# Biases of a routed transformer block, split into high and low parts during the input loads and fetched into two table rows through DRAM

### Which function is being tuned?

```python
x = L0_attn_a_x                                        # (8, 512, 256) f32
x = x + attn_a(layernorm(x))                           # xi = silu(x @ Win + bin_); scan with decay 0.9;
                                                       # y @ Wout + bout
x = x + ffn(layernorm(x))                              # softmax gate, top 2 of 8 experts,
                                                       # x @ We[e].T + be[e], weighted sum
x = x + attn_b(layernorm(x), ...)                      # qkvu = x @ Wqkvu.T + bqkvu; out @ Wout.T + bout
return x + ffn(layernorm(x))
```

### What does the change do?

The biases come as one array of 128 partitions x 24 elements. ScalarE and VectorE make its high and its low part before their first work on XH and XL. SyncE stores both to a DRAM array of two rows and loads the two rows of each table from there, ahead of the expert weights. GpSimd zeroes both tables before its first other work. `split_rows`, the two-partition copies of ScalarE and the constants `sel2` go.

```diff
-        be_raw = [tab[0:2, :, :].rearrange("p k l -> p (k l)") for tab in (cosT, sinT)]
...
-        rows_raw = XNR[0][0:2, :, :].rearrange("p t w -> p (t w)")[:, 0:ROWS_W]
+        BIAS_W = (NE * D + ROWS_W) // P
+        bias_raw, bias_hl = sb("bias_raw", [P, BIAS_W]), [sb(f"bias_hl{i}", [P, BIAS_W], F32R) for i in range(2)]
...
             sp.dma_start(wo_s[:], wo.rearrange("(k p) n -> p k n", p=P)).then_inc(ld_wo, 16)
+            bias_w = bias_both.rearrange("v (p c) -> v p c", p=P)
+            for v, ready in enumerate((bias_hi, bias_lo)):
+                sp.wait_ge(ready, 1)
+                sp.dma_start(bias_w[v, :, :], bias_hl[v][:, :].bitcast(F32)).then_inc(bias_out, 16)
+            sp.wait_ge(rows_zeroed, 2)
+            sp.wait_ge(bias_out, 32)
+            sp.dma_start(rows[0:2, :].bitcast(F32), bias_both[:, NE * D:]).then_inc(rows_in, 16)
+            sp.dma_start(be_rows[0:2, :].bitcast(F32), bias_both[:, 0:NE * D]).then_inc(be_in, 16)
             for e in range(NE):
...
             pe.wait_ge(ld_wout, 16)
-            pe.wait_ge(rows_done, 1)
-            pe.wait_ge(rows_hi, 2)
+            pe.wait_ge(rows_in, 16)
+            pe.wait_ge(ones_done, 1)
             pe.wait_ge(before_done, 1)
             a_body(0, 0, False, True, False, False)
...
-            pe.wait_ge(rows_done, 3)
+            pe.wait_ge(be_in, 16)
...
-            act.dma_start(rows_raw, rows2).then_inc(ld_rows, 16)
-            for h in range(2):
-                act.dma_start(be_raw[h], be2[:, h * NE * D // 2:(h + 1) * NE * D // 2]).then_inc(ld_be, 16)
+            act.dma_start(bias_raw[:, :], biases).then_inc(ld_bias, 16)
...
             act.wait_ge(ld_win, 16)
             act.activation(win_h[:], win_raw, ACT.Copy).then_inc(win_hi, 1)
+            act.wait_ge(ld_bias, 16)
+            act.activation(bias_hl[0][:, :], bias_raw[:, :], ACT.Copy).then_inc(bias_hi, 1)
             high_part(0, LN_A, None, 0)
             act.wait_ge(ld_par, 16)
             act.wait_ge(g_done, 1)
             inner(0)
             high_part(1, LN_A, a_win, MI)
-            act.wait_ge(ld_rows, 16)
-            act.wait_ge(rows_zeroed, 1)
-            act.activation(rows[0:2, :], rows_raw, ACT.Copy).then_inc(rows_hi, 1)
             act.wait_ge(fills_p, 2)
-            act.activation(ones2[:, :], ones_f[:, :], ACT.Copy).then_inc(rows_hi, 1)
+            act.activation(ones2[:, :], ones_f[:, :], ACT.Copy).then_inc(ones_done, 1)
             act.wait_ge(ld_con, 16)
             act.activation(before[:, :], con[:, slice(*CON["before"])], ACT.Copy).then_inc(before_done, 1)
...
-            act.wait_ge(ld_be, 32)
-            act.wait_ge(rows_zeroed, 2)
-            for h in range(2):
-                act.activation(be_rows[0:2, h * NE * D // 2:(h + 1) * NE * D // 2], be_raw[h], ACT.Copy).then_inc(rows_hi, 1)
             a_body(B - 1, 1, False, False, True, True, B // 2)
...
             pool.wait_ge(fills_p, 7)
+            pool.memset(rows[:, :].bitcast(F32), 0.0).then_inc(rows_zeroed, 1)
+            pool.memset(be_rows[:, :].bitcast(F32), 0.0).then_inc(rows_zeroed, 1)
             inv_std(0, LN_A)
-            pool.memset(rows[:, :].bitcast(F32), 0.0).then_inc(rows_zeroed, 1)
             inv_std(1, LN_A)
             inv_std(2, LN_A)
-            pool.memset(be_rows[:, :].bitcast(F32), 0.0).then_inc(rows_zeroed, 1)
...
             dve.wait_ge(win_hi, 1)
             dve.tensor_tensor(win_l[:], win_raw, win_h[:].bitcast(F32), ALU.subtract).then_inc(win_lo, 1)
+            dve.wait_ge(bias_hi, 1)
+            dve.tensor_tensor(bias_hl[1][:, :], bias_raw[:, :], bias_hl[0][:, :].bitcast(F32), ALU.subtract).then_inc(bias_lo, 1)
             low_part(0, LN_A)
...
-            def split_rows(n, high_count, whole_rows, raw):
-
-                dve.wait_ge(rows_hi, high_count)
-                dve.tensor_scalar(raw, raw, con[0:2, sel2:sel2 + 1], None, ALU.mult).then_inc(rows_a, 1)
-                dve.wait_ge(rows_a, n + 1)
-                dve.scalar_tensor_tensor(out=whole_rows, in0=whole_rows.bitcast(F32), scalar=con[0:2, sel2 + 1:sel2 + 2],
-                                         in1=raw, op0=ALU.mult, op1=ALU.add).then_inc(rows_done, 1)
-
             dve.wait_ge(ld_con, 16)
-            split_rows(0, 1, rows[0:2, :], rows_raw)
             dve.tensor_copy(NEXT[:, :], first_slot).then_inc(fills_v, 1)
...
             a_body(B - 2, 0, True, False, False, True, True)
-            for h in range(2):
-                split_rows(1 + h, 3 + h, be_rows[0:2, h * NE * D // 2:(h + 1) * NE * D // 2], be_raw[h])
             a_body(B - 1, 1, False, False, False, True, True)
...
-        "be2": np.stack([a["ffn_be"].reshape(-1)] * 2),
-        "rows2": np.stack([np.concatenate([bqkvu[D:3 * D], a["attn_a_bout"], a["attn_b_bout"]])] * 2),
+        "biases": np.concatenate([a["ffn_be"].reshape(-1), bqkvu[D:3 * D], a["attn_a_bout"], a["attn_b_bout"]]).reshape(P, -1),
...
+    bias_both = nc.dram_tensor("bias_both", (2, NE * D + ROWS_W), F32, kind="Internal").ap()
```

More of the change, by code:

```diff
@@ L74 @@
 CON, CON_W = columns(("ident", P), ("mask", P), ("pos", L), ("before", P), ("expert", NE), ("first", NE),
-                     ("place", B * T), ("tile", TILES), ("sel2", 2))
+                     ("place", B * T), ("tile", TILES))
 PAR, PAR_W = columns(("bin", MI), ("dp", MI), ("bp", MI * DS), ("cp", MI * DS), ("bq", KD), ("bu", KD), ("theta", KD),
@@ L87, in shape_constants @@
     c[:, slice(*CON["pos"])] = np.arange(L)[None, :]
-    c[0:2, slice(*CON["sel2"])] = [[0, 1], [1, -1]]
     c[:, slice(*CON["before"])] = np.triu(np.ones((P, P)), 1)
@@ L94, in shape_constants, with build @@
     return c
-def build(nc, x, consts, params, win, wout, wqkvu, wo, we, be2, rows2, slots, chosen, out):
+def build(nc, x, consts, params, win, wout, wqkvu, wo, we, biases, slots, chosen, bias_both, out):
     with ExitStack() as ctx:
@@ L109, in build @@
             con[:, slice(*CON[n])] for n in ("ident", "mask", "pos", "expert", "first", "place", "tile"))
-        sel2 = CON["sel2"][0]
         bin_s, dp_s, bq_s, bu_s, theta_s, lnw_s, lnb_s, bg_s, wg_s = (
@@ L202, in build @@
         ld_wq = [sem("ld_wq0"), sem("ld_wq1")]
-        ld_wo, ld_be, ld_rows = (sem("ld_" + n) for n in ("wo", "be", "rows"))
+        ld_wo, ld_bias = sem("ld_wo"), sem("ld_bias")
         ld_we = [sem("ld_we0"), sem("ld_we1")]
@@ L208, in build @@
             sem(n) for n in ("win_hi", "win_lo", "wq_hi", "wq_lo", "we_hi", "we_lo"))
-        rows_hi, rows_a, rows_done, bc_done, g_done = (sem(n) for n in ("rows_hi", "rows_a", "rows_done", "bc_done", "g_done"))
+        bias_hi, bias_lo, bias_out, rows_in, be_in, ones_done, bc_done, g_done = (
+            sem(n) for n in ("bias_hi", "bias_lo", "bias_out", "rows_in", "be_in", "ones_done", "bc_done", "g_done"))
         before_done = sem("before_done")
@@ L1648 @@
     slots = [nc.dram_tensor(f"slots{h}", ((NE * ROOM + NE) * P, ROW), F32, kind="Internal").ap() for h in range(2)]
+    bias_both = nc.dram_tensor("bias_both", (2, NE * D + ROWS_W), F32, kind="Internal").ap()
     chosen = [nc.dram_tensor(f"chosen{h}", (2 * HALF * L, D), F32, kind="Internal").ap() for h in range(2)]
-    build(nc, *args, slots, chosen, out)
+    build(nc, *args, slots, chosen, bias_both, out)
     r = run_bass_kernel_spmd(nc, [arrays], core_ids=[0])
```

### What does the profiler show before the change?

How to read it: one execution, slowest core, us unless ns; L and a number is a source line. 1 busy time by engine, 2 the same in 40 slices (tenths; PEclk the granted TensorE clock), 3 DMA queues, 4 the chain that set the end, 5 groups by cost and what they waited for, 6 DMA issues and landing times.

```text
span 752.3 us, 14410 instructions
## 1 busy us (share of the span) xinstructions
PE 598.0 (79%) x3728; PEld 534.0 (71%) x3729; DVE 498.9 (66%) x1712; ACT 256.8 (34%) x538; POOL 390.6 (52%) x399
## 2 busy tenths in 40 slices
PE   2789888896877587779999898998976789767840
PEld 2578777775877576667888787787965679767840
DVE  4799888888647475755776757676556645535545
ACT  2634333441334254443332313223130244424530
POOL 2132777666677777850223552524325176777760
PEclk9899999998799879989999999999988787979985
DMA  9240121131655568620312413101201265657969
GB/s 322 88 128 15 71 72 58 64 114 65 188 173 180 173 160 281 200 75 1 57 29 58 85 58 57 58 15 43 93 22 58 67 187 154 211 152 244 288 225 335
DMA packets 64843, 92.56 MB, mean 123 GB/s; under 512 B 9464, under 2 KB 49283, under 8 KB 64780
## 3 DMA queue, kind: packets, MB, share of 16 engines
q1 hardware_dynamic: 41392, 41.63, 19.2%
q0 software_dynamic: 18592, 40.18, 16.9%
q10 hardware_dynamic: 4796, 9.99, 4.3%
HBM read 47.34 MB, written 48.59 MB: 128 GB/s over the span
## 4 chain that ended last, share of the span: by engine, by line
PE 41%; DVE 14%; issue 12%; POOL 10%; DMA 10%; SPq 4%; ACT 3%; POOLq 0%; DVEq 0%; ACTq 0%
POOL slots L972 6%; DMA chosen<-work,DEST 5%; PE ps L641 5%; PE ps L402 4%; PE ps L423 4%; PE ps L266 3%; PE ps L268 3%; PE ps L267 3%; DMA work<-slots 3%; PE ps L501 3%; PE ps L488 3%; POOL chosen L1021 3%; PE ps L502 2%; PE ps L503 2%; DVE work L1145 2%
## 5 line engine op out<-in xcount | busy, mean ns | idle before, releaser
L972 POOL DMA_INDIRECT slots<-XNR,IDX x128 | 141.0, 1102 | 118.5 <-DVE IDX L1234 83.2
L1021 POOL DMA_INDIRECT chosen<-work,DEST x160 | 170.5, 1065 | 55.0 <-issue 36.6
L809 ACT ACTIVATE work<-ps,GW 128x256 f32<-128x256 f32 x160 | 67.2, 472 | 118.5 <-PE ps L504 63.4
L488 PE MATMUL ps<-con,work 128*128 128x128 f32 x320 | 56.8, 309 | 36.0 <-DMA work<-slots 19.5
L488 PEld LDWEIGHTS ps<-con,work 128*128 128x128 f32 x320 | 41.3, 159 | 41.5 <-issue 24.7
L402 PE MATMUL ps<-wout_s,work 128*128 128x256 f32 x256 | 67.7, 416 | 0.0
L402 PEld LDWEIGHTS ps<-wout_s,work 128*128 128x128 f32 x256 | 51.9, 213 | 7.4
L501 PE MATMUL ps<-we_h,win_h 128*128 x160 | 50.8, 317 | 6.4 <-ACT work L809 3.9
L501 PE MATMUL ps<-we_h,XH 128*128 x160 | 52.3, 327 | 4.5 <-DVE XL L1413 4.5
L1401 DVE TENSOR_TENSOR IND<-BESIDE,EC 128x2 f32<-128x2 f32 x80 | 12.4, 156 | 64.4 <-DMA chosen<-work,DEST 64.4
L881 ACT ACTIVATE work<-ps 128x256 f32<-128x256 f32 x32 | 12.3, 384 | 111.4 <-PE ps L609 58.1
(11 more groups left out here) (188 smaller groups left out, 1668.2 us busy)
## 6 DMA issues: line engine op xcount, KB each, us to landing
work<-slots SPq DMA_DIRECT2D x160, 130.0 KB
work<-chosen ACTq DMA_DIRECT2D x8, 1024.0 KB
slots<-PAD SPq DMA_DIRECT2D x32, 130.0 KB
X<-chosen POOLq DMA_DIRECT2D x8, 512.0 KB, 5.9
out<-X SPq DMA_DIRECT2D x8, 512.0 KB, 5.4
work<-chosen SPq DMA_DIRECT2D x4, 1024.0 KB, 8.9
X<-x SPq DMA_DIRECT2D x1, 3072.0 KB, 19.1
chosen<-work,DEST POOLq DMA_INDIRECT x160
```

The lines of the kernel that those rows point to most:

```text
L488: last = pe.transpose(ET4[j][:, at:at + P], XR[:, 2 * j + v, c * P:(c + 1) * P], ident)
L809: act.mul(YO[:, s, :], GB[j % 2][:, v * D:(v + 1) * D], GW[:, s:s + 1]).then_inc(e_y, 1)
L972: pool.indirect_dma_start(out=slots[half], out_offset=bass.IndirectOffsetOnAxis(ap=IDX[parity][:, j:j + 1], axis=0), in_=XNR[parity][:, t, ...
L1021: pool.indirect_dma_start(out=chosen[half], out_offset=bass.IndirectOffsetOnAxis(ap=DEST[:, s:s + 1], axis=0), in_=YO[:, s, :], in_offset= ...
```

### How long did it take before?

| what | us |
|---|---|
| time, median of 3 runs (lowest to highest) | 746.74 (746.48 to 749.29) |
| profiled execution: its own time / its span | 754.47 / 752.3 |
| busy: TensorE, VectorE, GpSimd, ScalarE | 598.0, 498.9, 390.6, 256.8 |
| chain that ended last: TensorE, VectorE, issue, GpSimd, DMA | 41%, 14%, 12%, 10%, 10% |
| ScalarE's queue, second half of wqkvu: issue at, until landing | 1.80, 8.8 |
| SyncE's queue, 3 MB of x: issue at, until landing | 3.58, 19.1 |
| ScalarE's first high part XH starts | 13.34 |
| VectorE's splitting of `be_rows`: from, to | 170.61, 175.82 |
| VectorE's moments and slots of entries behind it start | 175.75 |

### What did the forecast say?

VectorE was taken to bound the start of stage A, alternating with TensorE near its end. Savings of 2.0 + 1.2 + 0.4 + 1.8 = 5.4 us gave 741.3 us, 738.4 to 745.2 in 8 of 10 cases.

### Did it help?

Faster: a run takes 0.85% less time than it did.

| | before | after |
|---|---|---|
| time, median of 10 runs (lowest to highest), us | 748.67 (746.48 to 751.27) | 742.59 (737.95 to 745.26) |
| ratio, 95% interval | | 0.9915 (0.9894 to 0.9936) |
| profiled execution: its own time / its span, us | 754.47 / 752.3 | 739.65 / 737.8 |
| mean granted TensorE clock of the profiled execution | 0.897 | 0.913 |

The change makes the kernel 6.1 us faster, 0.85%.

The account below looks back on a forecast made before the run.

Parts of the forecast that it names:

- The two early instructions: Start of stage A: two VectorE instructions on two partitions, 0.74 and 1.27 us, go from its busiest stretch, saving 2.0 us.
- The memset of be_rows: Start of stage A: moved away from entry 2's normalisation (3.16 us against entry 1's 1.38), saving 1.2 of 1.8 us.
- Entry 0: Start of stage A: the memset of rows leaves entry 0's normalisation, saving 0.4 us, which ScalarE's new copy may eat.
- The end of the stage: Late stage A: four VectorE instructions of 5.2 us go; the residual then waits for TensorE, so only 1.8 us count.
- The way through DRAM: SyncE's stores and loads behind the 3 MB of x: through by 29 us, before TensorE asks for rows after 36 us.
- The strongest way to the other side: Before ScalarE's first XH: bias load lands only with x, everything starts 9.5 us later, about 751 us; slower overall 0.06.

### Why was the prediction right?

**The size and the side.** The prediction was 741.3 us, 5.4 us less than the 746.74 us that it started from, the median of three runs; measured were 6.1 us less (748.67 to 742.59 us, ratio 0.9915, 0.9894 to 0.9936), and 742.59 lies in the range of 738.4 to 745.2. The start was 1.9 us low and the gain 0.7 us too small, so the forecast time is off by 1.3 us. The main cause is the one it named: VectorE, whose order of work sets the pace at the start of stage A and again at its end, lost six instructions on two partitions, and a memset of GpSimd no longer runs beside its normalisation. With all of these put back into the changed kernel, and the new way of loading the biases kept, the time was 749.36 us against 749.33 for the kernel before (ratio 0.9997, 0.9973 to 1.0022).

**The two early instructions, 2.0 us: right at their place.** The prediction counted both in full. They took 0.74 and 1.27 us ahead of the moments of entry 2 (its mean and variance). With them alone put back, the distance from VectorE's low part of entry 1 to that of entry 2 grew by 2.06 us (17.25 to 19.31). The chain there is not quite as unbroken as the prediction said: behind the moments VectorE stands idle for 1.6 us, in both kernels, while GpSimd makes the reciprocal deviation (34.84 to about 36.2 us before); that lies on the same path and takes up nothing of the delay. Whether all 2.0 us last to the end of the kernel is not shown: with only these two put back the time was 744.23 us (0.9872 to 0.9944).

**The memset of be_rows, 1.2 of 1.8 us: right, also in what stays.** Before the change GpSimd zeroed the table be_rows beside the normalisation of entry 2, which took 3.16 us and takes 2.06 us now; an undisturbed one takes 1.38. So 1.1 us went, and 0.7 us stayed. GpSimd's two stores (2.08 us of issuing) moved up beside it, as the prediction expected; that they are the cause of the 0.7 us is inferred from the overlap. With the memsets put back at their old places it took 3.19 us again. The Trainium skill, GPSIMD Engine Reference, Key points, says that GpSimd shares its SBUF interfaces with VectorE and contends with its instructions in a 2-port mode or with two SBUF inputs. The trace agrees: the normalisation and the two-input additions are stretched (a scalar_tensor_tensor from 1.27 to 2.48 us beside a GpSimd subtraction of 1.28 us), while the BATCH_NORM_STATS2 of one input that the same subtraction overlaps now kept its 1.39 us.

**Entry 0, 0.4 us: neither shown nor refuted.** The prediction counted 0.4 us for the smaller memset, which had run beside entry 0's normalisation. That normalisation went from 1.98 to 1.38 us, and the first low part of XL starts 0.6 us earlier (13.97 to 13.36). By the low part of entry 1 the traces overlap: 26.40 to 27.13 us in the four with the slow normalisation, 26.12 to 26.81 in the four without, 0.2 us apart on average. ScalarE's new copy eats nothing: it ran from 11.22 to 11.44 us in a time when ScalarE was idle.

**The end of the stage, 1.8 of 5.2 us: right at the residual, too small behind it.** The prediction said that the last entry's residual would then wait for TensorE, so that only 1.8 of VectorE's 5.2 us count. In the kernel before it did not wait: TensorE's product was ready at 180.04 us and the residual's first half started at 181.34, held by VectorE's order. VectorE now waits 0.51 and 2.93 us there, and the normalisation behind it ends 1.7 us sooner relative to the routing choice. The mis-sized term is what follows: "the table, the first row loads and the logits follow at the same distance". From that choice to the experts' first transposes the trace shows 22.3 us before and 19.4 us after, 2.9 us instead of 1.8. From the end of the normalisation to those transposes it was 8.8 us before and 8.0 us with all the work put back, and is 7.3 to 7.9 us in the five traces without the late instructions, so this part is worth 0.9 us on average. TensorE's idle time ahead of the transposes of what that normalisation made fell too, from 4.0 and 3.7 us to between 2.1 and 2.2, and the mean granted clock of its work from there to the end of the logits rose from 0.51 and 0.59, near the lower level of 1.2 GHz, to between 0.69 and 0.78, a mix of the two levels; the logits' 16 products took 2.9 to 3.4 us instead of 3.6. That the shorter idle time is what raised the clock is not shown by a run of its own.

**The way through DRAM: free, as said.** The prediction gave nothing for storing both parts of the biases to DRAM and loading the rows from there. SyncE's stores went out at 16.69 us, their completion came about 6.4 us later, behind the 3 MB of x, and the loads of the rows were issued at 23.82; TensorE uses the rows first at 38.07 us and does not wait for them.

**The strongest way to the other side, 751 us: did not come.** It was that the new bias load lands only with the 3 MB of x and holds ScalarE's first work back by 9.5 us. The load, issued at 2.28 us on ScalarE's queue, landed after 8.9 us, at 11.2 us, although 3 MB of x, issued at 3.88 us, were under way in SyncE's queue until about 22.7 us. It did not wait for them. The Trainium skill, DMA: Bandwidth & Descriptors, Queues, rings and completion order, has the DMA engines go round robin between the queues that have work. The trace is in accord with that, with 8.9 us for this load and 18.8 us for the one of x, but as the bias load was issued first, it would also be in accord with service in order of issue.

**The sum.** In the traces the start gives 3.1 us, entry 0 up to 0.6 and the end 2.1 to 2.9 us: 5.2 to 6.6 us, against 6.1 us measured here and 6.4 us when the changed kernel was run again (749.07 to 742.68 us).

**What stays open.** How the gain divides by the end of the kernel: the times give 2.2 us for the start and 4.4 us for the end, each uncertain by about 2.7 us, and they do not exclude that the start is worth nothing. The late instructions alone, put back, gave only 1.9 us more, and they did not fall in the same place against GpSimd's subtraction as in the kernel before. The profiled executions of before and after differ by 14.5 us. By the experts' first transposes 8.5 us of that is there, of which 1.7 us are one entry that had the full clock in the one and not in the other. For the other 6 us, behind work that the change does not touch, no cause is known; the medians do not show them.

### What carries over to other kernels?

An instruction on two partitions costs VectorE as much as one on 128 of the same length (1.27 us for 2 x 1024, 1.21 us for the subtraction of 128 x 1024 that makes win_l); where VectorE or what waits for it sets the pace, put a small array over all partitions and split it while the inputs load (its two parts of 128 x 24 took 0.22 us of ScalarE and 0.18 us of VectorE here, for 7.2 us of VectorE before). Count such an instruction only as far as the next wait for another engine, and then look at TensorE's clock behind it. Do not judge a change of a few us by a single trace: two traces of the same changed kernel lay 2.3 us apart at the end of this stage. Look also at what GpSimd does beside VectorE's instructions: a memset moved into idle time was worth as much here as half of the instructions that were taken away at that place.

### What did the runs show of the hardware?

- One program on one core had executions from 737.95 to 745.26 us. In stage A this is visible as a period of an entry of 19.4 or 21.1 us, in other entries each time: after the same idle time of 2.4 us TensorE's next 18 matmuls took 2.8 us at a granted clock of 1.00 (2.4 GHz), or 4.5 us at a mean of 0.62, between that level and the half. A shift of 1.5 us at the start of the stage was gone at its end in one trace (memsets put back), while one of 3.75 us was there in full (everything put back: 168.62 after 164.90).
- A tiny VectorE instruction can be held up for longer than the GpSimd instruction recorded beside it: an addition of 128 x 32 in bf16 took 1.93 us instead of 0.24 and ended with a subtraction of 128 x 512 on GpSimd, recorded with 1.27 us. That the subtraction held it is inferred from the common end; the recorded starts are 0.6 us apart.
- Two stores of 12 KB, issued on SyncE's queue at 16.69 us, took 6.4 us to land, behind 3 MB of the same queue that landed at about 22.7 us. A load of 12 KB, issued on ScalarE's queue at 2.28 us with 1.5 MB ahead of it there, took 8.9 us.
